# A sort-and-scan graph kernel: three half-group row buffers and one ordered plan for SyncE, which moves nine tiles of rows and nine columns of nodes

**Profiler page.** The page is one execution under the profiler, slowest core; times in us unless marked ns, Lnnn a source line. Parts: engine busy times, 40 slices in busy tenths (PEclk is TensorE's granted clock), DMA queues, the critical chain, the costliest instruction groups (busy, mean ns, idle before and its releaser), DMA issues.

```text
span 1149.3 us, 23027 instructions
## 1 busy us (share of the span) xinstructions
PE 592.6 (52%) x5866; PEld 510.2 (44%) x5869; DVE 751.3 (65%) x1930; ACT 346.8 (30%) x1778; POOL 856.7 (75%) x896
## 2 busy tenths in 40 slices
PE   6889877373774444444467557444402323500046
PEld 6788767372674433334357247443402222400024
DVE  7999977778763444334497576444489998732924
ACT  6333345252453232333205135332211221300013
POOL 4777777777777777777777777777777777777774
PEclk9999999999999999999999965555555555555559
DMA  2010012013110101101010110101425645003421
GB/s 94 14 38 14 15 38 101 14 37 144 35 38 13 36 13 39 34 15 36 13 36 15 37 30 20 37 13 37 159 61 210 256 161 183 19 13 126 181 80 46
DMA packets 41453, 71.89 MB, mean 63 GB/s; under 512 B 21574, under 2 KB 35574, under 8 KB 39704
## 3 DMA queue, kind: packets, MB, share of 16 engines
q1 hardware_dynamic: 10568, 28.76, 7.6%
q0 software_dynamic: 27936, 15.57, 6.1%
q10 hardware_dynamic: 2864, 26.67, 5.8%
HBM read 30.33 MB, written 40.60 MB: 62 GB/s over the span
## 4 chain that ended last, share of the span: by engine, by line
POOL 45%; DVE 17%; issue 17%; PE 15%; ACT 3%; DMA 2%; DVEq 0%; POOLq 0%
POOL sorted L554 42%; DVE hot_c L949 4%; POOL got L599 2%; DVE rs L1216 2%; ACT hot_t L630 2%; PE match L788 2%; DVE rs L1218 2%; PE entry_p L798 2%; PE hot_tp L773 2%; PE match L789 2%; PE entry_p L799 2%; PE steps_p L767 2%; PE misc_p L879 1%; PE misc_p L754 1%; DVE hot_c L953 1%
## 5 line engine op out<-in xcount | busy, mean ns | idle before, releaser
L554 POOL DMA_INDIRECT sorted<-rows,place x799 | 775.4, 970 | 254.1 <-issue 240.4
L641 ACT ACTIVATE rank_of<-match 128x128 bf16<-128x128 f32 x806 | 209.7, 292 | 330.5 <-PE match L789 227.6
L798 PE MATMUL entry_p<-part,hot_t 95*128 95x33 bf16 x806 | 112.9, 243 | 249.3 <-DVE part L988 249.2
L788 PE MATMUL match<-hot_t 128*128 128x128 bf16 x806 | 178.9, 310 | 97.3 <-ACT hot_t L630 97.3
L798 PEld LDWEIGHTS entry_p<-part,hot_t 95*128 95x128 bf16 x806 | 97.8, 126 | 263.3 <-DVE part L988 263.2
L630 ACT COPY hot_t<-hot_tp 128x1024 bf16<-128x1024 bf16 (+1 forms) x101 | 102.0, 1010 | 324.8 <-PE hot_tp L773 323.6
L789 PE MATMUL match<-before,ident_b 128*128 128x128 bf16 x806 | 181.8, 314 | 0.0
L641 ACT ACTIVATION_READ_ACCUMULATOR rank_of<-match 128x1 f32 x806 | 180.3, 224 | 0.0
L788 PEld LDWEIGHTS match<-hot_t 128*128 128x128 bf16 x806 | 116.3, 146 | 119.5 <-issue 112.7
L1002 DVE TENSOR_TENSOR place<-base,rank 128x8 f32 (+2 forms) x101 | 17.0, 169 | 211.2 <-POOLq L565 156.0
L789 PEld LDWEIGHTS match<-before,ident_b 128*128 128x128 bf16 x806 | 118.5, 147 | 0.3 <-issue 0.3
(11 more groups left out here) (173 smaller groups left out, 857.7 us busy)
## 6 DMA issues: line engine op xcount, KB each, us to landing
scanned<-rs ACTq DMA_DIRECT2D x4, 4096.0 KB, 15.9
sorted<-rows SPq DMA_DIRECT2D x896, 0.1 KB
rows<-in_edge_attr SPq DMA_DIRECT2D x20, 640.0 KB
sorted<-rows,place POOLq DMA_INDIRECT x799
xs<-sorted SPq DMA_DIRECT2D x4, 2048.0 KB, 9.9
feat<-scanned SPq DMA_DIRECT2D x500, 0.2 KB
scanned<-rs ACTq DMA_DIRECT2D x1, 4288.0 KB, 12.9
scanned<-rs ACTq DMA_DIRECT2D x1, 3584.0 KB
```

What stands on the lines that cost most here:

```text
L554: pool.indirect_dma_start(out=sorted_d[s], out_offset=bass.IndirectOffsetOnAxis(ap=place[0:n, slot, t:t + 1], axis=0), in_=rows[0:n, slot, ...
L641: ins = nc.scalar.activation(rank_of[:, par, t, :], match[h][:, (t % (BT // 2)) * P:(t % (BT // 2) + 1) * P], ACT.Relu, accum_out=rank[:, ...
L788: nc.tensor.matmul(o, hot_t[:, par, t, :], hot_t[:, par, t, :], start=True, stop=False)
L798: nc.tensor.matmul(o, hot_t[0:HI, par, t, :], part1[0:HI, par, :, t], start=True, stop=False)
```

**Timings so far.**

| | kernel before |
| --- | --- |
| times, median | 1152.51 us |
| the profiled execution's own time | 1151.22 us |
| span of the profile | 1149.3 us |
| busy: GpSimd (POOL), VectorE (DVE) | 856.7 us (75%), 751.3 us (65%) |
| busy: TensorE (PE), ScalarE (ACT) | 592.6 us (52%), 346.8 us (30%) |
| indirect DMAs of the scatter (L554) | 799, mean 970 ns |
| indirect DMAs of the gather (L599) | 71, 961 and 952 ns |
| DMAs of SP, rows to `sorted` / nodes to `feat` | 896 / 500 |
| SP waited in L397 (`load_half`) for GpSimd | 177.8 us in 11 waits |

**Task.**

```python
seg_sum = jax.ops.segment_sum(edge_attr, row, num_segments=N)
seg_max = jax.ops.segment_max(edge_attr, row, num_segments=N)
cnt = jax.ops.segment_sum(ones, row, num_segments=N)
seg_mean = seg_sum / jnp.maximum(cnt, 1.0)
seg_max = jnp.where(cnt > 0, seg_max, 0.0)
h = jnp.concatenate([seg_sum, seg_max, seg_mean, u[batch]], axis=1)
h = jax.nn.relu(h @ W1 + b1)
out = layernorm(x + h @ W2 + b2)      # batch is all zero, eps 1e-5
```

**Modification.** Three buffers of a half instead of two; SP's order of work is one list of steps instead of a loop with additions. SP moves the last tile of nine batches (5, 11, 17, 23, 28, 34, 40, 88, 94) and nine node columns instead of seven tiles and four columns, so the scatter has 797 indirect DMAs and the gather 66. The index rows of the nodes pass through a ring of four. All 25 columns of the second part are fetched ahead of the last mend, whose DVE step stands ahead of both joins. The last block of two node columns is two blocks of one, whose square and sum are one ScalarE instruction. The first batch is transposed and ranked before the first part's counts are done.

```diff
-ROW_HALVES = tuple(range(2, 15, 2))
+RING_H = 3
+REST_SLOT = N_HALVES % RING_H * HALF
+ROW_BATCHES = (5, 11, 17, 23, 28, 34, 40, 88, 94)
 ROW_T = BT - 1
 ROW_N = 32
 PIECES = P // ROW_N
-NODE_S = 4
+NODE_S = 9
+NODE_RING = 4
...
         ("place", 48, 50), ("rest",), ("heads", 2), ("residual",), ("mend", 1), ("scan", 2, 0), ("scan", 2, 1), ("carry", 2),
-        ("join", 1, 0), ("mend", 2), ("join", 1, 1)]
+        ("mend", 2), ("join", 1, 0), ("join", 1, 1)]
 EARLY_J = 20
 
 
 POOL_PLAN = [("scatter", 0, 1), ("scatter", 1, 2), ("scatter", 2, 4), ("mend", 0), ("scatter", 4, 6), ("scatter", 6, 7), ("scatter", 7, 8),
              ("scatter", 8, 10), ("rest",), ("mend", 1), ("fetch", 0, NODE_S, NODE_S + 1), ("landed",), ("fetch", 0, NODE_S + 1, NODE_J),
-             ("fetch", 1, 0, EARLY_J), ("mend", 2), ("fetch", 1, EARLY_J, NODE_J), ("fetch", 2, 0, NODE_J)]
-
-BLOCKS = [4, 4, 4, 3, 3, 3, 2, 2]
+             ("fetch", 1, 0, NODE_J), ("mend", 2), ("fetch", 2, 0, NODE_J)]
+
+SP_PLAN = [('at', 0), ('get', 0), ('rows', 0, 0), ('rows', 0, 1), ('half', 3), ('rows', 0, 2), ('at', 1), ('rows', 0, 3),
+           ('get', 1), ('rows', 1, 0), ('half', 4), ('rows', 1, 1), ('at', 2), ('node_at',), ('rows', 1, 2), ('get', 2),
+           ('rows', 1, 3), ('half', 5), ('load', 0, 0), ('at', 3), ('rows', 2, 0), ('get', 3), ('rows', 2, 1),
+           ('rows', 2, 2), ('rows', 2, 3), ('half', 6), ('at', 4), ('rows', 3, 0), ('get', 4), ('rows', 3, 1),
+           ('rows', 3, 2), ('rows', 3, 3), ('half', 7), ('at', 5), ('rows', 4, 0), ('get', 5), ('rows', 4, 1),
+           ('rows', 4, 2), ('rows', 4, 3), ('half', 8), ('at', 6), ('rows', 5, 0), ('get', 6), ('rows', 5, 1),
+           ('rows', 5, 2), ('rows', 5, 3), ('half', 9), ('half', 10), ('rows', 6, 0), ('rows', 6, 1), ('rows', 6, 2),
+           ('rows', 6, 3), ('half', 11), ('nodes', 0, 4), ('half', 12), ('nodes', 4, 8), ('half', 13), ('nodes', 8, 12),
+           ('half', 14), ('nodes', 12, 16), ('half', 15), ('nodes', 16, 20), ('half', 16), ('nodes', 20, 24), ('half', 17),
+           ('nodes', 24, 25), ('at', 7), ('nodes', 25, 26), ('load', 1, 0), ('load', 1, 1), ('get', 7), ('nodes', 26, 27),
+           ('half', 18), ('rows', 7, 0), ('load', 1, 2), ('rows', 7, 1), ('rows', 7, 2), ('load', 1, 3), ('rows', 7, 3),
+           ('half', 19), ('rest',), ('nodes', 27, 28), ('at', 8), ('nodes', 28, 29), ('get', 8), ('nodes', 29, 30),
+           ('rows', 8, 0), ('rows', 8, 1), ('rows', 8, 2), ('rows', 8, 3), ('nodes', 30, 32), ('load', 2, 0),
+           ('load', 2, 1), ('nodes', 32, 36)]
+
+BLOCKS = [4, 4, 4, 3, 3, 3, 2, 1, 1]
...
+            def rows_moved(n):
+
+                moved = by_row(n, n % RING_H)
+                for k in range(PIECES if moved else 0):
+                    sp.wait_ge(row_out[n % RING_H][k], 16 * ROW_N * moved)
+
             def load_half(n):
 
-                g, h = n // 2, n % 2
-                if n >= 2:
-                    sp.wait_ge(scattered, (n - 1) * HALF)
-                if n - 2 in ROW_HALVES:
-                    for k in range(PIECES):
-                        sp.wait_ge(row_out[h][k], 16 * ROW_N * by_row(n - 2, h))
+                h, old = n % RING_H, n - RING_H
+                if old >= 0:
+                    sp.wait_ge(scattered, (old + 1) * HALF)
+                rows_moved(old)
                 w = HALF * BT * FE
                 sp.dma_start(rows[:, HALF * h:HALF * h + HALF, :, :].rearrange("p a b c -> p (a b c)"),
                              edge_main[:, n * w:n * w + w]).then_inc(rows_in[h], 16)
 
             load_half(0)
             load_half(1)
+            load_half(2)
...
+                sp.dma_start(rows[0:TAIL, REST_SLOT, REST_T, :], edges[N_EDGES - TAIL:N_EDGES, :]).then_inc(rest_in, 16)
+
+            def store_places(i):
+
+                b = ROW_BATCHES[i]
+                sp.wait_ge(place_ready, b + 1)
+                sp.dma_start(row_at_d[i, :].rearrange("(p n) -> p n", n=1),
+                             place[:, b % GB, ROW_T:ROW_T + 1]).then_inc(row_at_out, 16)
+
+            def load_places(i):
+
+                sp.wait_ge(row_at_out, 16 * (i + 1))
+                sp.dma_start(row_at[0:1, i % 2, :], row_at_d[i:i + 1, :]).then_inc(row_at_in, 16)
+
+            def row_piece(i, k):
+
+                b = ROW_BATCHES[i]
+                n = b // HALF
+                if k == 0:
+                    sp.wait_ge(row_at_in, 16 * (i + 1))
+                    sp.wait_ge(rows_in[n % RING_H], 16 * (n // RING_H + 1))
...
+                for j in range(NODE_RING):
+                    load_nodes(j)
+
+            def load_nodes(j):
+
+                sp.dma_start(node_at[0:1, j % NODE_RING, 0:NODE_P], node_at_d[j:j + 1, 0:NODE_P]).then_inc(node_at_in[j % NODE_RING], 16)
 
             def node_piece(i):
 
                 j, k = i // PIECES, i % PIECES
+                if i == 0:
+                    sp.wait_ge(mend_out, 16)
+                    sp.wait_ge(blank_out, 16 * NP_)
+                if k == 0:
+                    sp.wait_ge(node_at_in[j % NODE_RING], 16 * (j // NODE_RING + 1))
...
+                if k == PIECES - 1 and j + NODE_RING < NODE_S:
+                    load_nodes(j + NODE_RING)
...
-            AFTER = {2: [("load", 0, 0)],
-                     14: [("at",), ("nodes", 1)],
-                     15: [("nodes", 1), ("load", 1, 0), ("load", 1, 1), ("nodes", 2)],
-                     16: [("nodes", 1), ("load", 1, 2), ("nodes", 2), ("load", 1, 3)],
-                     17: [("nodes", 3)],
-                     18: [("nodes", 2), ("rest",), ("nodes", 4)]}
...
+            for step in SP_PLAN:
+                if step[0] == "half":
+                    load_half(step[1])
+                elif step[0] == "at":
+                    store_places(step[1])
+                elif step[0] == "get":
+                    load_places(step[1])
+                elif step[0] == "rows":
+                    row_piece(step[1], step[2])
+                elif step[0] == "load":
+                    load_chunk(step[1], step[2])
+                elif step[0] == "rest":
+                    load_rest()
+                elif step[0] == "node_at":
+                    node_places()
+                elif step[0] == "nodes":
+                    for i in range(step[1], step[2]):
+                        node_piece(i)
...
                     if s == 0:
                         copy_batch(0, 0)
+                        rank_batch(0, 0)
...
                     act.wait_ge(y_ready, k - 1)
-                    nc.scalar.activation(sq[:, a:b, :], y[:, a:b, :], ACT.Square).then_inc(sq_ready, 1)
+                    if b - a == 1:
+                        nc.scalar.activation(sq[:, a, :], y[:, a, :], ACT.Square, accum_out=var[:, a:b]).then_inc(sq_ready, 1)
+                    else:
+                        nc.scalar.activation(sq[:, a:b, :], y[:, a:b, :], ACT.Square).then_inc(sq_ready, 1)
                 if 0 <= k - 3 < NB:
                     a, b = blocks[k - 3]
-                    act.wait_ge(var_ready, k - 2)
+                    if b - a == 1:
+                        act.wait_ge(sq_ready, k - 2)
+                    else:
+                        act.wait_ge(var_ready, k - 2)
                     nc.scalar.activation(std[:, a:b], var[:, a:b], ACT.Sqrt, bias=eps_s[:, 0:1],
                                          scale=1.0 / FN).then_inc(std_ready, 1)
...
                         for a in range(a1):
                             count_batch(a, a % 2, BT, a == 0, a == a1 - 1, s)
+                            if a == 1:
+                                pe.wait_ge(const_ready, 1)
+                                turn_batch(0, 0)
...
-                    if s == 0:
-                        turn_batch(0, 0)
...
-                    v.tensor_reduce(var[:, a:b], sq[:, a:b, :], AX.X, ALU.add).then_inc(var_ready, 1)
+                    if b - a > 1:
+                        dve.wait_ge(sq_ready, k - 2)
+                        v.tensor_reduce(var[:, a:b], sq[:, a:b, :], AX.X, ALU.add).then_inc(var_ready, 1)
```

More of the change, by code:

```diff
@@ L128, in gnn_kernel @@
     counts_d = [nc.dram_tensor(f"counts_{s}", [HI * LO], F32, kind="Internal").ap() for s in range(NP_)]
-    row_at_d = nc.dram_tensor("row_at_d", [2, P], U32, kind="Internal").ap()
-    node_at_d = nc.dram_tensor("node_at_d", [max(NODE_S, 1), P], U32, kind="Internal").ap()
+    row_at_d = nc.dram_tensor("row_at_d", [len(ROW_BATCHES), P], U32, kind="Internal").ap()
+    node_at_d = nc.dram_tensor("node_at_d", [NODE_S, P], U32, kind="Internal").ap()
     def node_rows(k):
@@ L137, in by_row, with by_slot @@
     def by_row(n, h=None):
-        return len([k for k in ROW_HALVES if k <= n and h in (None, k % 2)])
+        return len([k for k in ROW_BATCHES if k // HALF <= n and h in (None, k // HALF % RING_H)])
+    def by_slot(b):
+        return len([k for k in ROW_BATCHES if k <= b and k % HALF == b % HALF])
     def by_partition(a):
@@ L191, in gnn_kernel @@
```

(66 more changed lines are left out.)

**Outcome.** New time over old: 1.0819, so slower.

The changed kernel takes 1246.6 us (median of 4, 1243.96 to 1248.82) against 1152.35 us before (median of 4): a ratio of 1.0819, 95% interval 1.0795 to 1.0843. It is 94 us slower.

A forecast was written before the change was run, and what follows sets the result against it. The prediction took GpSimd to bound the kernel before, and SP's in-order small DMAs after: third part's load at about 1130 us plus 102 less 2 us to the end, a span near 1230, time 1233 us, 8 in 10 between 1200 and 1262.

The forecast's parts named there:

- SyncE's list: SP's in-order small DMAs: 62.5 us a row tile, 50 us a node column, from 640 us before to 1012 us.
- The index wait: SP reaches the node indices at about 178 us, made at 208 and landed about 218: 40 us idle.
- The sum: Third part's load on SP: 79 + 9 x 62.5 + 8 x 50 + 40, plus 27 and 20, about 1130 us.
- The start: SP's first row tile waits for batch 5's places at 68 us and their DRAM trip, until about 79 us.
- the tiles and columns with their contention: Ahead of the third part's load: 9 x 62.5 + 8 x 50 us, plus about 20 us beside the scan's traffic.
- the 27 us of halves, index loads and landings: Small steps in SP's list: some 27 us for halves, index loads and slots that come free late.
- The tail: From the third part's load to the end: 102 us in the kernel before, less some 2 now.
- GpSimd's waits: GpSimd from about batch 35: halves 7, 8 and 9 each wait for a 62.5 us tile where it needs 50.
- The other way: Rival: SP never last, GpSimd keeps its pace, about 1146 us; faster by over 0.2% was given 0.10.
- The gain on GpSimd: Two scatters and five fetches taken off GpSimd, 7 x 1.27 = 9 us.
- The last mend: On GpSimd, the last mend's own latency keeps some 4 us of the 9 us gained.

**Why the prediction was right.**

**What decides is SyncE's list, and it was priced before the run.** SyncE (SP) issues one small DMA to a row, strictly in order. A row tile costs it some 62.5 us, a node column 50 us, in the trace before as in that after wherever no scan's traffic runs beside it (59.8 us for the 128 DMAs of a tile and 47.7 us for the 125 of a column, each with three loads of registers inside, and a fourth of 2.3 to 2.7 us ahead of it). The change raised the work from 7 tiles and 4 columns, 638 us (640 in the prediction), to 9 and 9, 1012 us. The load of the third part, on which the last scan, the last gather and the end hang, moved from 1047.0 to 1148.7 us, 101.7 us; from there to the end took 98.2 us instead of 102.3. The difference of the two is the whole 97.6 us of span. The load moved by less than the work grew, since SP had waited before: ahead of that load its list is longer by two tiles and four columns (eight of the nine stand there), 325 us, and its waits fell from 350 to 121 us, which leaves 96 of the 101.7. The main cause is that list, and the runs show it: moving only the index step inside it took the time from 1246.6 to 1217.7 us with every DMA still there; taking one more tile of 128 rows out took it to 1176.9 us; taking five columns out as well took it to 1150.8 us, the kernel before within its interval.

**The index wait.** The prediction had SP reach the node indices at about 178 us, find them made at 208 and landed at 218, 40 us lost. It was 175.9, 207.3 and 223.6 us, 48 us, because nine stores and their landing took 16.3 us where I took 10 and SP came 2 us earlier.

**The sum.** Predicted: 79 us to the first tile, nine tiles, eight columns, 40 us idle, 27 us for small steps, 20 us for pieces beside the scan's traffic; the terms give 1128.5, which I rounded to a load at 1130 us and a time of 1233. The load came at 1148.7 and the time was 1246.6, inside the range of 1200 to 1262. The start was 78, the tiles and columns with their contention 987 for 982; the index wait was 8 us too small and the 27 us of halves, index loads and landings were 35. The tail I took 2 us shorter and it was 4 us shorter. So the path was the one foretold, and all terms but the start and the tail were too small, by 21 us together.

**GpSimd's waits.** The prediction had GpSimd starve from batch 35, at halves 7, 8 and 9. It starved at half 6 already (7.8 us at 332 us) and then at those three (16.4, 12.1 and 15.1 us), since SP was some 10 us later than reckoned (6 us from the index wait, the rest from the next tile, whose last three pieces took 49.9 us where later ones took 44.4). These waits, 50 us above the plain gaps, were hidden behind the longer list in the changed kernel, and not free: with four columns on SP and the index wait left in, they came to 44.5 us, were the path, and the kernel took 1196.8 us. In the kernel with four columns and the index step moved, two gaps of 1.2 and 14.7 us were left and it took 1166.7 us; giving one tile back to GpSimd took both away and 15.8 us with them.

**The other way didn't come.** The prediction's rival had SP never last and 1146 us. SP issued the third part's load 43 us after GpSimd had begun its last scatter.

**The gain on GpSimd was real and out of reach.** Seven indirect DMAs of 1.27 us are 9 us, some 7 of them busy, and its busy time did fall by 5 us. It was traded at 62 us of SP for 1.27 us of GpSimd a tile. The Trainium skill, in "DMA: Bandwidth & Descriptors", section "Issuing engines are not separate DMA queues", says that a second issuing engine saves only the time of the sequencer that initiates the DMA, which is usually small beside the DMA itself. In this case that time isn't small: 0.41 us to issue a DMA of 0.1 KB, 128 times to a tile, one behind the other, is what the kernel's end waited for, while SP's waits for row DMAs to land come to 4.9 us in the whole span.

**The last mend.** The prediction took about 4 us of the five fetches' gain away for its latency. With nothing left to hide it, GpSimd waited 4.5 us between the mend's gather and the first fetch behind it. The gather, issued by GpSimd, and the write back, issued by ScalarE, took 2.50 and 2.30 us to land. For a DMA on the gather's path the Trainium skill gives a fixed cost of about 2 us, in "DMA: Bandwidth & Descriptors", section "Anatomy of one DMA — SWDGE (gpsimd) path". The trace has half a us more.

**What was not the cause.** The number of small DMAs as such: an indirect DMA of the scatter takes 972 ns, 970 before, and the time moved by 29 us with their number unchanged. TensorE's clock: its mean granted value fell from 0.803 to 0.643, yet the kernel with eight tiles and four columns has 0.626 and takes 1150.8 us, and that with eight tiles and nine columns 0.796 and takes 1176.9. The kernel before itself took 1149.87 us in an execution with a mean of 0.589 and 1149.71 in one with 0.993.

What stays open is whether a list with more than four columns, paced to the halves, ends below the kernel before; it wasn't tried.

**What to carry to other kernels.**

An engine that the busy table doesn't list can be the longest path: write down what each piece of an in-order issue list costs and add up everything ahead of each load that another engine needs. Work is moved at the rate of the two prices, here 62 us of SyncE for 1.27 us of GpSimd, and only as far as the waits of the receiving engine reach, which lie at certain places and not where the total says. Waits for data made late belong behind other work, with the store and the load as separate steps, and a ring of three buffers didn't save a user that empties in 50 us what its supplier needs 64 for: here it ran dry from the seventh of twenty halves on.

**What the runs showed of the hardware.**

A piece of 32 row DMAs takes SP 12.9 us at best, and up to 19.2 us in other stretches, the slowest next to the write of the 3584 KB of scanned rows. A wait for the rows just issued to land took 0.9 us in the changed kernel, 43 us behind the issue of that write. Begun 7 to 12 us behind that issue, it took 9.7 to 13.3 us in the three kernels with nine node columns and the index step moved, but 1.4 and 1.9 us in the two with four columns, where the piece ahead of it was some 5 us slower; what makes the difference isn't shown.

The issue of one DMA by SP is cheaper for nodes (125 in 47.7 us with three register loads of some 2.3 us between, 0.33 us each) than for rows (0.41 us). For rows each address is first worked out in a register operation of 37 ns, which is about half of the difference; the other half isn't accounted for.

TensorE's granted clock fell from 2.4 to 1.2 GHz near 320 us in the changed kernel (1.00 from 150 to 320 us, 0.52 from 320 to 530), where the kernel before had 1.00 from 320 to 530 us 0.91 from 530 to 700, and 0.50 only from 700 us on. The kernel with eight tiles and four columns had 0.50 from 320 to 530 us as well, with TensorE busy for 108.6 of the 210 us, against 107.7 in the kernel before at full clock. It ended with the kernel before all the same, so the clock cost nothing here; why it fell at one time and not at the other, the traces don't show.
